# A gather from fp32r halves, its low halves in VectorE's order, and the norms' shifts on GpSimd

### Which function is being tuned?

```python
# x (16, 512, 128), adj (16, 512, 512)
adj_hat = adj + eye;  d = sum(adj_hat, -1) ** -0.5
x = layernorm(x + relu((d[:, None] * adj_hat * d[None, :]) @ x @ W.T + b))      # first layer
h = relu(bn1(conv1(x)));  x_conv = relu(bn2(conv2(h)) + x)                       # conv2 has 17 taps
s = x @ w_se.T + b_se;  A = exp(-squared_distances(s))
msg = relu(x @ w_msg.T + b_msg);  x_nmp = A @ msg                                # the "gather"
gi = concat(x_conv, x_nmp) @ w_ih.T + b_ih;  gh = x @ w_hh.T + b_hh              # GRU gates
r, z = sigmoid(gi_r + gh_r), sigmoid(gi_z + gh_z)
out = layernorm(x + (1 - z) * tanh(gi_n + r * gh_n) + z * x)
```

### Which lines change?

Graph 1's messages are written by ScalarE straight into an fp32r tile `msg_h`, and VectorE writes `msg_l`. ScalarE copies the masked exponentials to high halves (`mask_hi`, two copies of 128x1024, into the x1 halves of the other parity), and VectorE writes their low halves into the room of `sig_h` (`mask_lo`, after the last part of conv2). TensorE gathers graph 1 with twelve fp32r products. In VectorE's list the scaling of the next pair's graph 1 and the mixed combinations are ordered around the low halves. The shift of each norm, −mean times rstd, was one VectorE instruction after a wait for GpSimd's power; now VectorE negates the mean at once and GpSimd multiplies after its power.

```diff
...
         sig_h, sig_l = (
             sb(name, [P, 2, len(ORDER), PW - 1], FP32R) for name in ("sig_h", "sig_l"))
         msg = sb("msg", [P, 2, NB, MSG + SE])
+        msg_h, msg_l = (sb(name, [P, NB, D], FP32R) for name in ("msg_h", "msg_l"))
         rowsR = sb("rowsR", [P, 2, NB, NB * ROWS])
         rowsL = sb("rowsL", [P, 2, NB, ROWS])
         dL = sb("dL", [P, 2, P], FP32R)
         em_both = sb("em", [P, 2, NB, N])
         em = [em_both[:, s] for s in range(2)]
+        em_l = sig_h[:].rearrange("p s k i -> p (s k i)")[:, 0:NB * N].rearrange("p (b n) -> p b n", b=NB)
+
+        def em_h(par):
+
+            return x1h_pair[1 - par], x1l_pair[1 - par]
+
         gc = sb("gc", [P, PHASES, 2, PT])
         xch, xcl = two("xch", [P, N], FP32R), two("xcl", [P, N], FP32R)
         dR = nmh = two("nmh", [P, N], FP32R)
...
                     mm = nc.tensor.matmul(bank(GATHER_BANK[s]), msg[:, s, b, 0:D], em[s][:, b, :], start=b == 0, stop=b == NB - 1)
                 mm.then_inc(nm_mm, 1)
 
+            def gather_halves(pair, par):
+
+                pe.wait_ge(eml_ok, pair + 1)
+                pe.wait_ge(msgl_ok, pair + 1)
+                for b in range(NB):
+                    mm = split3(bank(GATHER_BANK[1]), msg_h[:, b, :], msg_l[:, b, :], (em_h(par)[b // 2][:, b % 2, :], em_l[:, b, :]),
+                                b == 0, b == NB - 1)
+                mm.then_inc(nm_mm, 1)
+
             def cols(g):
                 return slice(g * D, (g + 1) * D)
 
...
                     aggregate(pair + 1, 0)
                     aggregate(pair + 1, 1)
                     aggregate_through(pair + 1, 0)
-                gather(pair, 1)
+                gather_halves(pair, par)
                 if not last:
                     aggregate_through(pair + 1, 1)
                 if first:
...
 
             def message_out(pair, s):
                 act.wait_ge(mb_ok, of_pair(pair, 2 * s + 1, 4))
-                nc.scalar.activation(msg[:, s, :, 0:D], msg[:, s, :, 0:D], ACT.Relu).then_inc(msg_ok, 1)
+                nc.scalar.activation(msg_h[:] if s == 1 else msg[:, 0, :, 0:D], msg[:, s, :, 0:D], ACT.Relu).then_inc(msg_ok, 1)
+
+            def mask_hi(pair, par, first):
+
+                act.wait_ge(em_ok, after(pair, 1))
+                if not first:
+                    act.wait_ge(in_mm, after(pair - 1, 1))
+                for h in range(2):
+                    i = nc.scalar.activation(em_h(par)[h][:], em[1][:, 2 * h:2 * h + 2, :], ACT.Copy)
+                i.then_inc(emh_ok, 1)
 
             def state_factor_end():
                 act.wait_ge(tz_ok, after(PAIRS - 1, 1))
...
                 exps(pair, 1, first)
                 message_out(pair, 0)
                 message_out(pair, 1)
+                if first:
+                    mask_hi(0, 0, True)
                 if not last:
                     degree(pair + 1, 1)
+                if not first:
+                    mask_hi(pair, par, False)
                 if first:
                     act.wait_ge(staged_in, 16)
                     weights_hi(CONV2_WEIGHTS, GATE_WEIGHTS)
...
             def blocks(x):
                 return x.rearrange("p (b d) -> p b d", b=NB)
 
-            def norm(pair, s, src, m, st, rs, mv_ok, var_ok):
+            def norm(pair, s, src, m, st, rs, sh, mv_ok, var_ok, minus_mean_ok):
 
                 for b in range(NB):
                     nc.vector.bn_stats(st[s][:, b, :], src[:, b, :])
...
                 i.then_inc(mv_ok, 1)
                 dve.wait_ge(mv_ok, after(pair, s))
                 nc.vector.tensor_scalar(rs[s][:], m[s][:, :, 1], EPS, None, ALU.add).then_inc(var_ok, 1)
-
-            def norm_shift(pair, s, m, rs, sh, rstd_ok, shift_ok):
-
-                dve.wait_ge(rstd_ok, after(pair, s))
-                nc.vector.scalar_tensor_tensor(sh[s][:], m[s][:, :, 0], -1.0, rs[s][:], ALU.mult, ALU.mult).then_inc(shift_ok, 1)
+                nc.vector.tensor_scalar(sh[s][:], m[s][:, :, 0], -1.0, None, ALU.mult).then_inc(minus_mean_ok, 1)
 
             def scale_in(pair, s):
                 dve.wait_ge(dinv_ok, after(pair, s))
...
 
             def first_layer_norm(pair, s):
                 dve.wait_ge(y0_ok, after(pair, s))
-                norm(pair, s, y0[s], mv, stats, rstd, mv_ok, var_ok)
+                norm(pair, s, y0[s], mv, stats, rstd, shift, mv_ok, var_ok, minus_mean_ok)
 
             def second_half_norm():
                 dve.wait_ge(rstd_ok, 2)
...
                     dve.wait_ge(restored[s], loaded(pair - 1))
                 nc.vector.tensor_tensor(em[s], em[s], adjT[s][:], ALU.mult).then_inc(em_ok, 1)
 
+            def mask_lo(pair, par):
+                dve.wait_ge(emh_ok, pair + 1)
+                dve.wait_ge(c2_mm, of_pair(pair, 4, 5))
+                for h in range(2):
+                    i = nc.vector.tensor_tensor(em_l[:, 2 * h:2 * h + 2, :], em[1][:, 2 * h:2 * h + 2, :], em_h(par)[h][:].bitcast(FP32), ALU.subtract)
+                i.then_inc(eml_ok, 1)
+
+            def message_lo(pair):
+                dve.wait_ge(msg_ok, after(pair, 1))
+                nc.vector.scalar_tensor_tensor(msg_l[:], msg[:, 1, :, 0:D], 0.0, msg_h[:].bitcast(FP32), ALU.max, ALU.subtract).then_inc(msgl_ok, 1)
+
             def by_phase(v, half):
                 return v.rearrange("p s (i r) -> p r s i", r=PHASES)[:, 2 * half:2 * half + 2]
 
...
 
             def second_norm(pair, s):
                 dve.wait_ge(y1_mm, after(pair, s))
-                norm(pair, s, blocks(bank(Y1_BANK[s])), mv1, stats1, rstd1, mv1_ok, var1_ok)
+                norm(pair, s, blocks(bank(Y1_BANK[s])), mv1, stats1, rstd1, shift1, mv1_ok, var1_ok, minus_mean1_ok)
 
             def norm_first_stats():
                 dve.wait_ge(y1_mm, after(PAIRS - 1, 0))
...
                 i.then_inc(mv1_ok, 1)
                 dve.wait_ge(mv1_ok, after(PAIRS - 1, s))
                 nc.vector.tensor_scalar(rstd1[s][:], mv1[s][:, :, 1], EPS, None, ALU.add).then_inc(var1_ok, 1)
+                nc.vector.tensor_scalar(shift1[s][:], mv1[s][:, :, 0], -1.0, None, ALU.mult).then_inc(minus_mean1_ok, 1)
 
             def out_norm_end():
                 dve.wait_ge(rstd1_ok, after(PAIRS - 1, 1))
...
                 h = slice(half * HALF, (half + 1) * HALF)
                 dve.wait_ge(end_n, half + 1)
                 nc.vector.scalar_tensor_tensor(minus_new[1][:, h], tz[1][:, h], 1.0, nT[1][:, h], ALU.subtract, ALU.mult).then_inc(end_minus, 1)
-
-            def second_shift(pair, s):
-                norm_shift(pair, s, mv1, rstd1, shift1, rstd1_ok, shift1_ok)
-
-            def first_shift(pair, s):
-                norm_shift(pair, s, mv, rstd, shift, rstd_ok, shift_ok)
 
             def body(pair, par, first=False, last=False):
                 if not first:
...
                 mask(pair, 1)
                 if not first:
                     second_norm(pair - 1, 1)
-                    second_shift(pair - 1, 0)
                 if not last:
                     scale_in(pair + 1, 0)
-                if not first:
-                    second_shift(pair - 1, 1)
+                if first:
+                    mask_lo(0, 0)
                 combine_mixed(pair, 0)
                 if first:
                     weights_lo(CONV2_WEIGHTS, GATE_WEIGHTS)
+                else:
+                    mask_lo(pair, par)
+                    if not last:
+                        scale_in(pair + 1, 1)
                 combine_mixed(pair, 1)
-                if not last:
-                    scale_in(pair + 1, 1)
+                if first:
+                    scale_in(1, 1)
+                message_lo(pair)
                 xc_lo(pair, 0)
                 xc_lo(pair, 1)
                 nm_lo(pair, 0)
...
                     first_layer_norm(pair + 1, 0)
                 nm_lo(pair, 1)
                 if not last:
-                    first_shift(pair + 1, 0)
                     first_layer_out(pair + 1, 1)
                     first_layer_sum(pair + 1, 1)
                     first_layer_norm(pair + 1, 1)
                 gate_r_out(pair, 0)
                 if not last:
                     x1_lo(pair + 1, 1 - par, 0)
-                    first_shift(pair + 1, 1)
                 state_factor(pair, 0)
                 new_state_in(pair, 0)
                 if not last:
...
             first_layer_sum(0, 0)
             first_layer_norm(0, 0)
             small_weights()
-            first_shift(0, 0)
             first_layer_out(0, 1)
             first_layer_sum(0, 1)
             first_layer_norm(0, 1)
             weights_lo(0, CONV1_WEIGHTS)
             x1_lo(0, 0, 0)
-            first_shift(0, 1)
             second_half_norm()
             small_weights_folded()
             weights_lo(CONV1_WEIGHTS, up_to("B1"))
...
             pair_loop(body)
             state_end(0)
             state_end(1)
-            second_shift(PAIRS - 1, 0)
             norm_end_stats(0)
             norm_end_stats(1)
```

(25 more changed lines are left out.)

### What does the profiler show before the change?

How to read it: one execution, slowest core, us unless ns; L and a number is a source line. 1 busy time by engine, 2 the same in 40 slices (tenths; PEclk the granted TensorE clock), 3 DMA queues, 4 the chain that set the end, 5 groups by cost and what they waited for, 6 DMA issues and landing times.

```text
span 437.6 us, 6980 instructions
## 1 busy us (share of the span) xinstructions
PE 419.7 (96%) x2339; PEld 325.7 (74%) x2339; DVE 357.0 (82%) x895; ACT 264.8 (61%) x538; POOL 135.1 (31%) x128
## 2 busy tenths in 40 slices
PE   5998979999999999999999999999999999999993
PEld 4967836898478965889478975899568974889573
DVE  2388897898779987899689987899878987799745
ACT  3257763775566736767457746768357745765334
POOL 1051240424232270324413271323513251421213
PEclk9899999999999999999999999999999999999998
DMA  7940355107250355206360263405351073000011
GB/s 276 324 178 17 107 194 134 49 2 257 80 167 27 102 187 158 84 1 202 114 191 24 91 198 108 134 1 192 116 183 40 15 276 85 12 1 1 1 49 48
DMA packets 42644, 48.44 MB, mean 111 GB/s; under 512 B 1648, under 2 KB 25840, under 8 KB 42480
## 3 DMA queue, kind: packets, MB, share of 16 engines
q1 hardware_dynamic: 42608, 47.99, 33.9%
HBM read 43.79 MB, written 4.19 MB: 110 GB/s over the span
## 4 chain that ended last, share of the span: by engine, by line
PE 82%; DVE 6%; ACT 4%; DMA 3%; issue 3%; POOL 1%; DVEq 0%; SPq 0%; POOLq 0%; ACTq 0%
PE ps L344 16%; PE ps L345 15%; PE ps L346 15%; PE ps L380 10%; PE ps L488 10%; PE ps L428 3%; PE ps L386 3%; DMA first_weights<-in_first_weights 2%; PE ps L438 2%; PE ps L564 2%; PE ps L408 1%; PE ps L481 1%; DMA adjN<-in_adjN 1%; ACT adjN L666 1%; POOL rstd L1334 1%
## 5 line engine op out<-in xcount | busy, mean ns | idle before, releaser
L1334 POOL TENSOR_TENSOR rstd<-rstd,neg_half 128x4 f32<-128x4 f32 x32 | 49.8, 1556 | 148.7 <-DVE rstd L909 146.5
L344 PE MATMUL ps<-sig_h,w2h 128*128 128x256 f32 x320 | 92.8, 290 | 1.8 <-ACT sig_h L700 1.1
L345 PE MATMUL ps<-sig_l,w2h 128*128 128x256 f32 x320 | 90.8, 284 | 0.0
L346 PE MATMUL ps<-sig_h,w2l 128*128 128x256 f32 x320 | 90.7, 283 | 0.0
L344 PEld LDWEIGHTS ps<-sig_h,w2h 128*128 128x128 f32 x320 | 60.7, 190 | 4.6 <-ACT sig_h L700 2.3
L345 PEld LDWEIGHTS ps<-sig_l,w2h 128*128 128x128 f32 x320 | 60.4, 189 | 0.3
L346 PEld LDWEIGHTS ps<-sig_h,w2l 128*128 128x128 f32 x320 | 60.4, 189 | 0.0
L488 PE MATMUL ps<-em,msg 128*128 128x512 f32 x128 | 57.4, 592 | 0.0
L380 PE MATMUL ps<-adjT,yd 128*128 128x512 f32 x112 | 49.5, 594 | 2.5 <-POOL adjT L1342 1.8
L778 ACT ACTIVATE xch<-gc 128x512 fp32r<-128x512 f32 x16 | 16.8, 1096 | 51.9 <-DVE gc L1075 51.9
L1371 POOL TENSOR_TENSOR gate_tiles<-gate_tiles,x1T 128x512 f32<-128x512 f32 x16 | 23.8, 1490 | 65.4 <-DVE gate_tiles L1105 60.3
(11 more groups left out here) (169 smaller groups left out, 963.2 us busy)
## 6 DMA issues: line engine op xcount, KB each, us to landing
adjT<-in_adjT SPq DMA_DIRECT2D x15, 1024.0 KB, 5.3
adjN<-in_adjN SPq DMA_DIRECT2D x14, 1024.0 KB, 5.8
adjT<-in_adjT SPq DMA_DIRECT2D x18, 256.0 KB, 4.3
xN<-in_xN SPq DMA_DIRECT2D x16, 256.0 KB, 2.8
out<-mixed SPq DMA_DIRECT2D x15, 256.0 KB, 2.7
em<-in_w2T SPq DMA_DIRECT2D x1, 1088.0 KB, 7.0
adjN<-in_adjN SPq DMA_DIRECT2D x2, 512.0 KB, 3.9
gate_tiles<-in_staged SPq DMA_DIRECT2D x1, 576.0 KB, 8.5
```

Source lines behind the costliest of these rows:

```text
L344: nc.tensor.matmul(o, wh, parts[0], start=start, stop=False)
L345: nc.tensor.matmul(o, wh, parts[1], start=False, stop=False)
L346: return nc.tensor.matmul(o, wl, parts[0], start=False, stop=stop)
L1334: nc.gpsimd.tensor_tensor(out_, src, neg_half[:, 0:out_.shape[1]], ALU.pow).then_inc(done, 1)
```

### What were the times without the change?

| what | us |
|---|---|
| median of three runs (lowest, highest) | 436.73 (436.31, 436.75) |
| the profiled execution, its own time | 439.38 |
| its span | 437.6, mean granted TensorE clock 0.992 |
| TensorE busy | 419.7 (96%) |
| VectorE busy | 357.0 (82%) |
| ScalarE busy | 264.8 (61%) |
| GpSimd busy | 135.1 (31%) |
| a power of 128x4 on GpSimd in the x1 chain (222.46) | 1.02 |
| a subtraction of 128x132 on GpSimd, mean of 16 | 0.52 to 0.72 |

### What was predicted before the run?

TensorE was taken to bound the kernel around the change. 436.7 − 1.4 (shorter gather) + 1 (last pair) + 7 (delayed aggregations) gave about 443 us, range 434.5 to 450.

### Did it help?

Run time went up by 4.5%.

The changed kernel takes 458.14 us (median of 4, 455.58 to 458.62) against 436.74 us for the kernel before (median of 4, 436.31 to 437.31). The ratio is 1.0451, with a 95% interval of 1.0419 to 1.0484: it is slower.

What follows compares the result with a forecast made beforehand.

Steps and rivals of the forecast that it cites:

- They exclude each other: VectorE's mask (2.29 us) and GpSimd's power beside it (2.99 us instead of about 1) were said to block each other.
- The order of turns: On GpSimd and VectorE: self-loop add ends near 212 us, degree 1's power near 214, graph 1's scaling and self-loops near 216.
- 1 to 2 us per pair over six pairs, about 7 us: Delay on the road to the aggregations from VectorE and GpSimd taking turns, 1 to 2 us per pair, about 7 us.
- The last pair: With nothing there to cover the low halves (mask 2.3 us, messages 0.7), it gives back about 1 us.
- Little of that reaches the end: TensorE's shorter graph 1 gather saves 0.64 us per pair; the x1 transposes' input leaves about 0.2, 1.4 over seven.
- The strongest way to the other side: GpSimd adds before the subtractions, x1 chain has more slack: 0.64 us times seven kept, less 1, 433.3 us; chance 0.24 faster.

### Why was the prediction wrong in size and right in direction?

**The main cause, shown.** VectorE's low halves of the masked exponentials (two subtractions of 1.2 us with both inputs in SBUF) were put ahead of the scaling of the next pair's graph 1 and of the second combination of conv2's parts, into the stretch in which GpSimd adds the self-loops and takes a power. The two engines excluded each other, so the instructions stood in one line: the scaling of graph 1 ended 8.0 us after the start of gather 0 (TensorE's gather of graph 0) where it ended after 6.3 us, and TensorE, which had run without a gap there, started the product after the aggregations 2.22 us later. That repeats in the six pairs behind the first: 313.5 us for the stretch that took 300.4 us. It is 13.1 of the 19.2 us by which the two traces differ. With the same work moved behind the scaling and the combinations it took 301.5 us; with the order kept and GpSimd's two adds cut to 8 columns it took 300.7 us; with the adds whole and the order of before it had been 300.4 us. So it takes both, the order and the adds. With the halves alone, without the shifts on GpSimd, the kernel took 457.0 us against 438.7 us for the kernel before; with the shifts alone, 436.9 us.

**"They exclude each other" held.** The prediction read this from one power that took 2.99 us beside a mask instead of about 1. After the change the add took 2.24 us beside the low halves instead of 1.26 and ended 1.12 us after the first of them; the second low half took 2.28 us instead of 1.2 and ended 1.08 us after the add. So each ended its own working time, less 0.1 us, after the other's end. The Trainium skill ("SBUF — State Buffer", section "Who interferes with whom") says that a VectorE instruction with two SBUF inputs contends with a GpSimd instruction that reads SBUF. The Trainium skill ("SBUF — State Buffer", section "Summary: rules for kernel authors") adds that the second one to issue is then fully blocked until the first finishes. The trace agrees: the add issued 0.1 us after the first low half and ended 1.12 us behind it, not later in proportion. The Trainium skill ("SBUF — State Buffer", section "Who interferes with whom") also says that a VectorE instruction with at most one SBUF input outside the 2-port modes doesn't contend. The trace agrees here too: a combination that read PSUM for one input took its usual 0.74 us at 216.07, beside a power.

**The order of turns held.** The prediction had the first self-loop add end 4.5 us after the start of graph 0's gather (measured 4.2), the power of graph 1's degrees 6.5 us (measured 6.2), and the scaling and self-loops of graph 1 8.5 us (measured 8.0).

**The failed step is the sum behind it: "1 to 2 us per pair over six pairs, about 7 us".** It measured 2.19 us a pair, 13.1 us, with the shorter gather's saving already in it. The sum was low by its own times: it had the scaling of graph 1 end 8.5 us after gather 0's start where the second aggregation wanted it at 6.9, which is 1.6 us a pair and 9.6 us over six. And the count ended at the second aggregation. Up to there the delay was 1.3 us (0.84 us at the start of the first aggregation and 0.48 us within the two), inside the 1 to 2 us. It didn't follow what stood behind the scaling in VectorE's list: the second combination started 7.9 us after gather 0's start instead of 4.0, so ScalarE wrote `xch`, the high half of the combined result, late and then the copy of the first aggregate late, and TensorE waited another 0.72 us for that. The product behind the aggregations so started 2.22 us late.

**A term was missing: the first pair, 4.9 us.** The prediction counted "six pairs" and left the first out. There the low halves come first of all, behind a wait of 1.47 us for ScalarE's high halves, and the scaling of graph 1 last. TensorE waited 4.40 us for the scaling, where it had waited 0.74 us, and behind that wait the granted clock was at its lower level (0.58 and 0.56 in the mean): eight products took 5.29 us instead of 3.67. The longer wait (3.7 us) and the slower products (1.6 us) are read from the trace and cover the loss. Moving only the low halves brought the first pair from 58.0 to 55.5 us (53.1 before), in a trace in which the clock did not fall. With that order again and a shorter chain behind, the clock fell there (0.58 and 0.57) and the first pair took 56.3 us.

**The last pair was undersized.** About 1 us was forecast; the stretch from its gather 0 to the end grew by 2.3 us. The wait for the messages' low half was 2.22 us, and behind it the granted clock fell to its lower level (0.64 and 0.51 in the mean of two stretches of 2 us): eight of the twelve new products came every 0.43 us instead of every 0.23.

**"Little of that reaches the end" held.** The shorter gather (0.64 us per pair) was said to be lost at the next pair's x1 transposes, save 0.2 us, because their input comes over a chain that starts earlier and gets 0.1 us longer by the shift on GpSimd. From the product behind the first aggregation to the transposes it was 8.02 us before and 7.87 us after, 0.15 us less, and ScalarE began the normalised rows 0.37 us after the power's end instead of 0.27. With the low halves last it was 8.09 us and the pairs were no shorter than before (50.2 us for 50.1), and with two blocks' statistics left out of that chain the six pairs of that kernel fell from 301.5 to 299.1 us; the same cut in the kernel before moved nothing (300.3 us for 300.4).

**The strongest way to the other side**, GpSimd slipping its adds in ahead and the saving kept, didn't happen: the add began 0.1 us after the first low half.

**What stays open.** The timed ratio of the kernel with the low halves last (1.0137, 1.0071 to 1.0203) is above what its one trace explains. Its first pair stayed 2.4 us longer than before; the trace shows VectorE's low weights waiting 3.27 us for ScalarE's high weights, which stand behind the two new high copies, but no run isolates this. How much of the loss in the first and the last pair is the wait and how much the clock behind it wasn't isolated either.

### What carries over to other kernels?

Before moving VectorE work with two SBUF inputs into a stretch, look at what GpSimd does in that stretch, and add both engines' times as if one engine did them. Then follow the delay to the last instruction behind it in every list: here the add and the scaling gave 1.3 of the 2.2 us, and a copy on a third engine most of the rest. A saving on the leading engine is worth only the slack of the next input that it waits for (0.15 of 0.64 us here), so measure that slack first.

### What did the runs show of the hardware that was not expected?

A GpSimd add of only 8 columns took 1.18 us when it met a VectorE subtraction of 128x1024, and 0.20 us alone: the wait for the other engine is booked as busy time of the small instruction. GpSimd's busy time rose from 135.1 to 155.7 us by such waits and by its 32 new multiplies. A multiply of 128x4 on GpSimd took 0.20 us where a power of the same size took 1.02 us.

The prologue's clock differs between executions of the same code: 0.83 from 10 to 20 us in the trace of before and 1.00 in that of its variant with fewer statistics, where gather 0 started 2.7 us earlier.

The clock behind a wait differs too. Ahead of the new gather of the last pair TensorE waited 2.22 us both after the change and with the low halves last; behind it the granted clock was 0.64 and then 0.51 in the first trace and 1.00 in the second.
